# One VectorE product for two units in the scan phases of a fused vision kernel

## What was changed

The product is issued once for an even unit and the next one: one instruction of 2x512 elements per partition over two neighbouring banks of psX, with B broadcast over the two. The four psX banks become one tensor. VectorE's order is then products of u and u+1, scan of u-1, scan of u. Nothing else moves.

```diff
-        psX = [pb(f"psX{b}", [C, T]) for b in range(XREPS)]
+        psX = pb("psX", [C, XREPS, T])
...
-            def product(c, p, u):
-                need(eng, x_filled, c * UNITS + u + 1)
+            def products(c, p, u):
+                need(eng, x_filled, c * UNITS + u + 2)
                 if u == 0:
                     wait_drained(eng, "bsel0", c)
-                eng.tensor_tensor(psX[u % XREPS][:, :], bb[p][:, :], psX[u % XREPS][:, :],
-                                  ALU.mult).then_inc(product_done, 1)
+                pair = psX[:, u % XREPS:u % XREPS + 2, :]
+                eng.tensor_tensor(pair, bb[p][:, :].unsqueeze(1).broadcast_to([C, 2, T]), pair,
+                                  ALU.mult).then_inc(product_done, 2)
...
                 for u in range(UNITS):
-                    product(c, p, u)
+                    if u % 2 == 0:
+                        products(c, p, u)
                     if u > 0:
                         scan(c, p, u - 1)
```

More of the change, by code:

```diff
@@ L602, in _ @@
             eng.wait_ge(wdt_filled, 1)
-            eng.tensor_copy(wdt[:, :, :], psX[0][:, :]
+            eng.tensor_copy(wdt[:, :, :], psX[:, 0, :]
                             .rearrange("p (k m) -> p k m", m=128)).then_inc(wdt_ready, 1)
@@ L657, in scan @@
                 need(eng, scan_done, g - UNITS + 1)
-                source = psX[u % XREPS]
                 if rev:
-                    eng.tensor_tensor_scan(hs[:, u, ::-1], da[:, u % DECAYS, ::-1], source[:, ::-1],
+                    eng.tensor_tensor_scan(hs[:, u, ::-1], da[:, u % DECAYS, ::-1], psX[:, u % XREPS, ::-1],
                                            hs[:, u, 0:1], ALU.mult, ALU.add).then_inc(scan_done, 1)
                 else:
-                    eng.tensor_tensor_scan(hs[:, u, :], da[:, u % DECAYS, :], source[:, :],
+                    eng.tensor_tensor_scan(hs[:, u, :], da[:, u % DECAYS, :], psX[:, u % XREPS, :],
                                            hs[:, u, T - 1:T], ALU.mult, ALU.add).then_inc(scan_done, 1)
@@ L702, in _ @@
                 i, b = k // 2, k % 2
-                mm = eng.matmul(psX[0][:, 128 * k:128 * k + 128], W["wdtr"][0:32, 128 * i:128 * i + 128],
+                mm = eng.matmul(psX[:, 0, 128 * k:128 * k + 128], W["wdtr"][0:32, 128 * i:128 * i + 128],
                                 W["wdt"][0:32, 128 * b:128 * b + 128], start=True, stop=True)
@@ L797, in replicate_x @@
                 for _ in range(2 if u in plan["twice"] else 1):
-                    mm = eng.matmul(psX[u % XREPS][:, :], lanes[:, s, :], stack[:, b, r, 1, :], start=True, stop=True)
+                    mm = eng.matmul(psX[:, u % XREPS, :], lanes[:, s, :], stack[:, b, r, 1, :], start=True, stop=True)
                 mm.then_inc(x_filled, 1)
```

## The computation

```python
def step(h, inp):
    dt_t, B_t, C_t, x_t = inp
    dA = jnp.exp(dt_t[:, :, None] * A)
    h = dA * h + (dt_t * x_t)[:, :, None] * B_t[:, None, :]
    y = jnp.einsum('bds,bs->bd', h, C_t)
    return (h, y)
```

## Where the time went without the edit

| | before |
|---|---|
| median of 2 runs | 27154.51 us |
| the profiled execution | 27114.9 us, span 27113.1 us |
| TensorE (PE) busy | 21128.7 us, 78% |
| VectorE (DVE) busy | 22889.6 us, 84% |
| ScalarE (ACT) busy | 15579.2 us, 57% |
| GpSimd (POOL) busy | 18254.2 us, 67% |
| granted TensorE clock, mean | 0.908 |

### One profiled run, no edit

The page is one execution under the profiler, slowest core; times in us unless marked ns, Lnnn a source line. Parts: engine busy times, 40 slices in busy tenths (PEclk is TensorE's granted clock), DMA queues, the critical chain, the costliest instruction groups (busy, mean ns, idle before and its releaser), DMA issues. The chain is left out here.

```text
span 27113.1 us, 443474 instructions
## 1 busy us (share of the span) xinstructions
PE 21128.7 (78%) x104498; PEld 7952.0 (29%) x104498; DVE 22889.6 (84%) x27558; ACT 15579.2 (57%) x24596; POOL 18254.2 (67%) x15394
## 2 busy tenths in 40 slices
PE   7888788888777777777777777777877777777777
PEld 3444344443222222222222222222522222222222
DVE  6666677778999999998999999998778888888888
ACT  4444444424666666665666666665755555555555
POOL 0000111115999999998988898998567777777777
PEclk9999899999999999998999999998888888888888
DMA  4544777642111111111111111111511111111111
GB/s 82 78 77 69 81 79 77 69 94 69 35 35 34 35 35 35 34 35 36 36 36 38 36 38 36 37 36 39 167 46 28 28 28 28 28 29 29 29 29 27
DMA packets 1429725, 1301.31 MB, mean 48 GB/s; under 512 B 635312, under 2 KB 1057456, under 8 KB 1425904
## 3 DMA queue, kind: packets, MB, share of 16 engines
q1 hardware_dynamic: 1027904, 946.32, 14.7%
q10 hardware_dynamic: 393120, 313.27, 8.9%
q0 software_dynamic: 7056, 25.69, 0.2%
HBM read 303.02 MB, written 206.05 MB: 19 GB/s over the span
## 5 line engine op out<-in xcount | busy, mean ns | idle before, releaser
L442 POOL TENSOR_TENSOR chunked_hc<-chunked_hs,chunked_cc 128x512 f32<-128x512 f32 x3136 | 3937.0, 1271 | 1432.6 <-PE chunked_psY L811 825.3
L442 POOL TENSOR_TENSOR backward_hc<-backward_hs,backward_cc 128x512 f32<-128x512 f32 x3136 | 3936.5, 1272 | 566.9 <-PE backward_psY L811 429.9
L442 POOL TENSOR_TENSOR forward_hc<-forward_hs,forward_cc 128x512 f32<-128x512 f32 x3136 | 3927.9, 1271 | 360.2 <-PE forward_psY L811 255.1
L663 DVE TENSOR_TENSOR_SCAN forward_hs<-forward_da,forward_hs,forward_psX 128x512 f32<-128x512 f32 x3136 | 3986.8, 1274 | 0.0
L660 DVE TENSOR_TENSOR_SCAN backward_hs<-backward_da,backward_hs,backward_psX 128x512 f32<-128x512 f32 x3136 | 3983.5, 1273 | 0.0
L663 DVE TENSOR_TENSOR_SCAN chunked_hs<-chunked_da,chunked_hs,chunked_psX 128x512 f32<-128x512 f32 x3136 | 3983.2, 1273 | 0.0
L551 ACT ACTIVATE chunked_da<-chunked_psD,chunked_decay 128x512 f32<-128x512 f32 x3136 | 2082.7, 683 | 1214.0 <-PE chunked_psD L790 1106.1
L648 DVE TENSOR_TENSOR chunked_psX<-chunked_bb,chunked_psX 128x512 f32<-128x512 f32 x3136 | 2126.1, 681 | 699.8 <-PE chunked_psX L798 653.9
L551 ACT ACTIVATE backward_da<-backward_psD,backward_decay 128x512 f32<-128x512 f32 x3136 | 2077.7, 682 | 1070.7 <-PE backward_psD L790 1064.7
L551 ACT ACTIVATE forward_da<-forward_psD,forward_decay 128x512 f32<-128x512 f32 x3136 | 2076.1, 682 | 964.3 <-PE forward_psD L790 944.6
L648 DVE TENSOR_TENSOR backward_psX<-backward_bb,backward_psX 128x512 f32<-128x512 f32 x3136 | 2124.3, 680 | 439.8 <-PE backward_psX L798 430.6
(11 more groups left out here) (342 smaller groups left out, 45100.9 us busy)
## 6 DMA issues: line engine op xcount, KB each, us to landing
ah_st<-ah_parts ACTq DMA_DIRECT2D x1344, 112.0 KB, 4.7
av_st<-av_parts ACTq DMA_DIRECT2D x1344, 112.0 KB, 5.0
forward_stack<-forward_parts SPq DMA_DIRECT2D x2352, 64.0 KB, 2.0
backward_stack<-backward_parts SPq DMA_DIRECT2D x2352, 64.0 KB, 2.0
chunked_stack<-chunked_parts SPq DMA_DIRECT2D x2352, 64.0 KB, 2.0
le_hin<-h_att SPq DMA_DIRECT2D x28, 1120.0 KB, 5.8
le_vin<-v_att SPq DMA_DIRECT2D x28, 1120.0 KB, 5.7
forward_xin<-x SPq DMA_DIRECT2D x98, 257.0 KB, 2.7
```

Source lines behind the costliest of these rows:

```text
L442: eng.tensor_tensor(hc[:, u % SUMS, :], hs[:, u, :], cc[p][:, :], ALU.mult).then_inc(c_done, 1)
L663: eng.tensor_tensor_scan(hs[:, u, :], da[:, u % DECAYS, :], source[:, :], hs[:, u, T - 1:T], ALU.mult, ALU.add).then_inc(scan_done, 1)
```

## On the chip

Run time went up by 5.1%.

The changed kernel took 28534.31 us, the median of 2 runs (28527.86 to 28540.76), against 27154.51 us before. The ratio is 1.0508, 95% interval 1.0463 to 1.0553: it is slower by 5%.

What follows compares the result with a forecast made beforehand. The prediction took VectorE's products and scans as the limit, with GpSimd nearly as full and TensorE's replicas often late. From 27155 us it took 663 saved and added 658 of waiting: 27150 us, range 26650 to 27950.

Steps and rivals of the forecast that it cites:

- an odd replica with too little time: Scan phases: TensorE's doubled replica takes 0.59 us of the 1.27 us scan, leaving about 0.6 us for work it is behind by.
- The saving, forecast at 663 us: VectorE, scan phases: one wide product for two narrow saves about 141 ns a pair, 663 us or 2.4% over 4704 pairs.
- The new waiting, forecast at 0.1 to 0.2 us a pair: VectorE's products wait longer for TensorE's replicas: 470 to 940 us over 4704 pairs, 658 us in the sum.
- The alternative that the prediction named as the strongest: TensorE's queue stalls on the odd replica, delaying ScalarE's exponentials: 0.3 us a pair, 27903 us; slower by over 2%: chance 0.27.
- GpSimd as the next limit: Forward phase: GpSimd busy 474 us of 500 against VectorE's 476; VectorE can fall below it, so GpSimd's gaps begin to count.

## Looking back

### Why the prediction was wrong

It forecast 27150 us (26650 to 27950), no change, and gave slower by over 2% a chance of 0.27. Measured were 28534 us. It saw the right mechanism, an odd replica with too little time, and sized both terms of its sum wrongly: the waiting too small and the saving too large.

**The main cause.** VectorE's order became product of a pair, scan of the unit before it, scan of the pair's first unit. The second replica of a pair can be written only after the first of two scans and is due after the second: one scan, 1.2 us, where the old order left two products and two scans, 3.5 us. TensorE works in order and often has more than 1.2 us in front, so VectorE waits: 3447 us before the products instead of 1439. Four runs show it. With two narrow products in the changed order the kernel took 28303 us, so 1147 us of the loss need no wide instruction; with the same narrow products followed by the pair's own two scans, which gives the 3.5 us back, it took 27303 us. The wide product followed by its own scans took 27957 us. And the kernel before, with nothing changed but that the odd unit's replica waits for one scan more, went from 27156 to 27944 us. The loss lies in two of the three phases: forward and backward each took over 650 us longer, the chunked phase 71 us.

**The saving, forecast at 663 us, was 320 us.** The step took 681 + 681 - 1221 = 141 ns per pair from the durations of two narrow products and one wide one. But VectorE's instructions overlap. The timeline of the kernel before:

```profile
9006.46 0.68 DVE L648 TENSOR_TENSOR forward_psX<-forward_bb,forward_psX 128x512 f32<-128x512 f32 x1
9007.05 1.27 DVE L663 TENSOR_TENSOR_SCAN forward_hs<-forward_da,forward_hs,forward_psX 128x512 f32<-128x512 f32 x1
9008.23 0.68 DVE L648 TENSOR_TENSOR forward_psX<-forward_bb,forward_psX 128x512 f32<-128x512 f32 x1
```

The scan starts 0.59 us after a product of 0.68 us, and the next product 1.18 us after a scan of 1.27 us: each start already hides 0.09 us of the one before. An unbroken pair took 2 x (0.59 + 1.18) = 3.54 us before; after, product to product is 3.47 us:

```profile
9012.02 1.20 DVE L649 TENSOR_TENSOR forward_psX<-forward_bb,forward_psX 128x1024 f32<-128x1024 f32 x1
9013.13 2.44 DVE L663 TENSOR_TENSOR_SCAN forward_hs<-forward_da,forward_hs,forward_psX 128x512 f32<-128x512 f32 x2
9015.49 1.20 DVE L649 TENSOR_TENSOR forward_psX<-forward_bb,forward_psX 128x1024 f32<-128x1024 f32 x1
```

That is 0.07 us a pair, and 4704 pairs make 329 us; VectorE's busy time fell by 320 us, 68 ns a pair. The Trainium skill, "Vector Engine (DVE) Microarchitecture Reference", section "Measured stream behaviour on trn2", gives about 75 ns of fixed cost per instruction after queue overlap, from streams of one operation on integers. The 68 ns of this case, for one instruction less per pair, lie near it.

**The new waiting, forecast at 0.1 to 0.2 us a pair (0.14 in the sum), was 0.37 us** (1746 us of added idle time over 4704 pairs; before the products alone it was 2008 us, as VectorE idled less at other places). This is the step that turned the outcome. It saw the short deadline and the sums ahead of the replica, but it took an average where the waits come whole. In one forward chunk of the changed kernel TensorE waits 2.33 us for ScalarE's softplus and then works 1.94 us on sums before it writes the odd replica of unit 19. The replica starts 2.9 us after its bank is free, takes 1.03 us, and the product waits 2.87 us. By an estimate from these numbers the old 3.5 us would have left about 0.5 us of that wait. With the sums moved behind the odd replica the kernel took 27843 us, 692 us less, so they are one part of the block and not all of it. The alternative that the prediction named as the strongest, 0.3 us a pair and 27903 us, was the better estimate and still too low, also because it counted the 663 us.

**GpSimd as the next limit** did not come up. The prediction had it only 2 us less busy than VectorE in 500 us of the forward phase, and its gaps beginning to count. From 9000 to 9500 us it was busy 425 us, less than the 474 us before, and in this stretch it idled 64 us waiting for scans, against 5 us before.

**The clock** was not in the sum. The granted clock fell from 0.908 to 0.884, and the same 104498 matmuls took 889 us more of TensorE. The eight sum matmuls of a block take 1.94 us in the wait described here and 1.06 us in this row of the kernel before, the two levels of 1.2 and 2.4 GHz:

```profile
9019.12 1.06 PE L811 MATMUL forward_psY<-forward_hc,forward_w 128*32 128x512 f32 x8
```

Both kernels have slow blocks, of 1.7 us or more: 574 of 2352 before, 805 of 2352 after. In the wait described here the granted clock was 1.00 while TensorE idled from 9019.70 to 9022.03, and 0.50 from 9023 to 9025 us, when the sums and the late replica ran. So a wait can make the work behind it longer. The clock enlarges the loss and is not its main cause. With the pair's own scans behind it the clock came back to between 0.904 and 0.906 (wide product) and between 0.908 and 0.915 (narrow products). In the kernel before, with only the odd replica one scan later, 788 us were lost at a clock of 0.903. Writing every replica twice brought the clock from 0.884 to 0.895 and the time rose to 28709 us. How many of the 1380 us are the clock's was not separated.

**What stays open.** In the changed order the wide product made the kernel 231 us slower than two narrow ones (one run), and why is not known. These 231 us belong to the loss; the other 1147 us come with the order.

### What to carry to other kernels

Before merging two instructions, write down for each input buffer what has to end before it may be refilled and what runs until it is needed; merging moves the second half's deadline ahead by everything that stood between the two, and an in-order producer then passes its longest block on as a wait. The saving is read from the distance between starts, not from the sum of the durations. If merging is still wanted, choose what runs behind the merged instruction so that both buffers come free early: with its own scans behind it the same pair was 1000 us faster with narrow products and 577 us faster with the wide one. None of these forms was faster than the kernel before.

### What the runs showed of the hardware

- In these timelines a VectorE instruction that doesn't need the one ahead starts 0.09 us before the record of that one ends; a scan right behind its own product starts 0.19 us after it. Against an overlapped start that is 0.28 us, four times the 0.07 us that the wide product saves. The wide product with its own scans pays this in nearly each pair: 900 us of idle time before the scans, where the changed kernel has 56 us.
- In the changed order, taking the wide product for two narrow ones lowered VectorE's work by 234 us and the kernel was slower by 231 us (one run of the narrow form). Less work on an engine that waits was no gain here; that it was a loss of this size is not explained.
- After TensorE had idled 2.33 us its granted clock went from 1.00 to 0.50, and eight matmuls took 1.94 us instead of 1.06 us.
